# Graph attention: butterfly transfers at fixed steps, loads in order of need, later copies, statistics in three groups

### What does this kernel compute?

```python
def gat_layer(x, adj, W, a_self, a_neigh, b):      # N = 512, H = 8 heads of 64
    feat = jnp.einsum('nf,hfo->hno', x, W)
    attn_self = jnp.einsum('hno,ho->hn', feat, a_self)
    attn_neigh = jnp.einsum('hno,ho->hn', feat, a_neigh)
    e = attn_self[:, :, None] + attn_neigh[:, None, :]
    e = jax.nn.leaky_relu(e, 0.2)
    e = e + -1e10 * (1.0 - adj)[None, :, :]
    alpha = jax.nn.softmax(e, axis=-1)
    out = jnp.einsum('hnm,hmo->hno', alpha, feat) + b[:, None, :]
    out = jnp.transpose(out, (1, 0, 2)).reshape(out.shape[1], -1)
    return jax.nn.elu(out)

def per_graph(x, a):
    h = gat_layer(x, a, W0, a_self0, a_neigh0, b0)
    return gat_layer(h, a, W1, a_self1, a_neigh1, b1)
x = x + jax.vmap(per_graph)(ctx_512, _layernorm(x))   # the adjacency is layernorm(x)
x = x + routed_ffn(_layernorm(x)); x = x + cross_attention(_layernorm(x), ctx_512); x = x + gated_ffn(_layernorm(x))
```

### What does the change do?

The sync queue's order is rewritten: contexts and weights are loaded at set steps, the second layer's turned weights move to it from ScalarE's queue, and a butterfly store and the next load stand at steps 14 and 18 of each 56, with the wait for the landed store before the next load. The butterflies' pieces are shifted by one pair. The copy of the turned sums, the division and the exponential of elu come one step later (18, 20, 21), `low` has two buffers, and the last pair's elu is on VectorE. The first two side copies are on ScalarE. Statistics are in three groups: graph 0, graph 1 (steps 2 and 3), graphs 2 and 3 (steps 38 to 45). The second layer's vectors move from step 5 to 17, the latent product from step 3 to 20 of a segment, the back transpose from 25 to 26.

```diff
-        CHUNKS, ROWS, BACK = (9, 11, 13, 15), 14, 25
+        CHUNKS, ROWS, BACK = (9, 11, 13, 15), 14, 26
-        INVERSE, ROW_COPY, DIVIDE, LOW_EXP = 12, 17, 19, 20
-        SELF, COLS, LATENT = 15, 23, 3
+        INVERSE, ROW_COPY, DIVIDE, LOW_EXP = 12, 18, 20, 21
+        SELF, COLS, LATENT, VECTOR = 15, 23, 20, 17
...
-            if i == 5:
+            if i == VECTOR:
                 found.append(("vector", 1))
...
-        SPREAD = 7
+        PIECES = ((0, 1), (2,), (3,), (4, 5), (6,), (7,), ())
+        SPREAD = len(PIECES)
...
             load_x(0)
+            load_context(1)
             store_scores(0)
             for head in range(NR):
                 load_neighbours(head)
-            load_context(1)
             load_x(1)
-            sp.dma_start(weights[1][:, :, :], d["W1"]).then_inc(w_loaded[1], 16)
-            load_x(2)
-            load_x(3)
-            load_latent(0)
-            load_context(2)
-            sp.wait_ge(side_filled, use_of["vector", 1] + 1)
-            butterflies.load(sp, 0)
-            for i in range(NT, TILES):
+            for i in range(2, TILES):
                 segment, step = i // SEG, i % SEG
+                if i == 6:
+                    sp.dma_start(room[:, :, :], d["W1_turned"]).then_inc(room_loaded, 16)
+                if i == 9:
+                    load_latent(0)
+                if i in (13, 17):
+                    load_x(2 + (i - 13) // 4)
+                if i == 21:
+                    load_context(2)
+                    sp.dma_start(weights[1][:, :, :], d["W1"]).then_inc(w_loaded[1], 16)
+                if i == 25:
+                    sp.wait_ge(side_filled, use_of["vector", 1] + 1)
+                    butterflies.load(sp, 0)
...
-                if i - 7 in (PT * SPREAD, 2 * PT * SPREAD, 3 * PT * SPREAD):
-                    s = (i - 7) // (PT * SPREAD) - 1
-                    butterflies.store(sp, s)
-                    butterflies.load(sp, s + 1)
-            butterflies.store(sp, B - 1)
+                quarter, phase = divmod(i - PT, PT * SPREAD)
+                if quarter and phase == 14:
+                    butterflies.store(sp, quarter - 1)
+                if quarter and phase == 18 and quarter < B:
+                    butterflies.load(sp, quarter)
+            sp.wait_ge(butterflies.stored, 16 * B)
...
             def after_elu(pair):
-                s, at = divmod(pair, SPREAD)
-                for n in range(at + (at > 3), at + (at > 2) + 1):
-                    if s < B:
+                s, at = divmod(pair - 1, SPREAD)
+                if 0 <= s < B:
+                    for n in PIECES[at]:
                         butterflies.step(pool, s, n)
...
-                pe.wait_ge(w_loaded[layer], (96, 32)[layer])
+                if layer:
+                    pe.wait_ge(room_loaded, 16)
+                else:
+                    pe.wait_ge(w_loaded[0], 64)
...
-            root(0, slice(0, NT))
+            root(0, GROUPS[0])
+            act.wait_ge(side_filled, use_of["vector", 0] + 1)
+            act.activation(vectors[0][:, 0, :], side_ps[0][:, 0:2 * GH], ACT.Copy).then_inc(side_free, 1)
+            act.wait_ge(side_filled, use_of["scores", 0] + 1)
+            act.activation(rows_made[:, :], side_ps[1][0:2 * GH, :], ACT.Copy).then_inc(side_free, 1)
...
-                    if pair:
-                        act.wait_ge(elu_ready, pair)
-                    act.activation(low[:, :], side_ps[use_of["rows", pair] % 2][:, :], ACT.Copy
+                    if pair >= 2:
+                        act.wait_ge(elu_ready, pair - 1)
+                    act.activation(low[:, pair % 2, :], side_ps[use_of["rows", pair] % 2][:, :], ACT.Copy
...
+            def last_elu():
+                pair = PAIRS - 1
+                lower, out = low[:, pair % 2, :], head_out[:, pair % 2, :]
+                dve.wait_ge(low_exp, pair + 1)
+                dve.tensor_scalar(lower, lower, 1.0, -1.0, ALU.min, ALU.add).then_inc(mask_step, 1)
+                dve.wait_ge(mask_step, B * MASK_STEPS + 1)
+                dve.wait_ge(elu_ready, pair)
+                dve.tensor_tensor(out, out, lower, ALU.max).then_inc(elu_ready, 1)
...
-                if 2 <= i < 8:
+                if i in (2, 3):
                     statistics(2 * i)
                     statistics(2 * i + 1)
...
+                if 38 <= i < 46:
+                    statistics(i - 30)
...
     def load(self, sp, s):
+        if s:
+            sp.wait_ge(self.stored, 16 * s)
...
     def store(self, sp, s):
         sp.wait_ge(self.butterfly, (self.STEPS + 1) * (s + 1))
         sp.dma_start(self.target[:, :, s * self.COLS:(s + 1) * self.COLS], self.a[:, :, :]).then_inc(self.stored, 16)
-        sp.wait_ge(self.stored, 16 * (s + 1))
```

More of the change, by code:

```diff
@@ L89, in gat_step @@
         hidden_t = sb("g_hidden_t", [P, 2, GP, N])
-        head_out, low = sb("g_head_out", [P, 2, N]), sb("g_low", [P, N])
+        head_out, low = sb("g_head_out", [P, 2, N]), sb("g_low", [P, 2, N])
         mask = sb("g_mask", [P, 2, NT, N])
@@ L114, in gat_step @@
         out_ps = [ps(f"g_out_ps{i}", [P, N]) for i in range(2)]
-        x_loaded, x_rest = sem("g_x_loaded"), sem("g_x_rest")
-        w_loaded = [sem("g_w0_loaded"), sem("g_w1_loaded")]
+        x_loaded = [sem("g_x0_loaded"), sem("g_x1_loaded"), sem("g_x_rest")]
+        w_loaded, room_loaded = [sem("g_w0_loaded"), sem("g_w1_loaded")], sem("g_room_loaded")
+        bias_loaded = sem("g_bias_loaded")
         ctx_loaded = [sem("g_ctx_loaded1"), sem("g_ctx_loaded2"), sem("g_ctx_loaded3")]
@@ L121, in gat_step @@
         stats_done, var_done, std_done = sem("g_stats_done"), sem("g_var_done"), sem("g_std_done")
-        VARIANCE, INVERSE_ROOT = (NT + 1, T + 3), (NT + 2, T + 4)
+        VARIANCE, INVERSE_ROOT = (NT + 1, 2 * NT + 3, T + 5), (NT + 2, 2 * NT + 4, T + 6)
+        GROUPS = (slice(0, NT), slice(NT, 2 * NT), slice(2 * NT, T))
         mask_step = sem("g_mask_step")
@@ L188, in load_x @@
                 sp.dma_start(x_res[:, b * NT:(b + 1) * NT, :], d["x"][b].rearrange("(t p) c -> p t c", p=P)
-                             ).then_inc(x_rest if b else x_loaded, 16)
+                             ).then_inc(x_loaded[min(b, 2)], 16)
             def load_context(g):
@@ L222, in _ @@
                 load_neighbours(head)
-            load_context(1)
             load_x(1)
-            sp.dma_start(weights[1][:, :, :], d["W1"]).then_inc(w_loaded[1], 16)
-            load_x(2)
-            load_x(3)
-            load_latent(0)
-            load_context(2)
-            sp.wait_ge(side_filled, use_of["vector", 1] + 1)
-            butterflies.load(sp, 0)
-            for i in range(NT, TILES):
-                segment, step = i // SEG, i % SEG
+            for i in range(2, TILES):
+                segment, step = i // SEG, i % SEG
+                if i == 6:
[10 more added lines that the diff above has]
+                    butterflies.load(sp, 0)
                 if step == SELF + 5 and segment + 1 < len(SEGMENTS):
                     store_scores(segment + 1)
-                if i % NT == 0 and i // NT + NR - 1 < HEADS:
+                if i >= NT and i % NT == 0 and i // NT + NR - 1 < HEADS:
                     load_neighbours(i // NT + NR - 1)
@@ L257, in elu @@
                 pool.wait_ge(low_exp, pair + 1)
-                pool.tensor_scalar(low[:, :], low[:, :], 1.0, -1.0, ALU.min, ALU.add).then_inc(low_ready, 1)
+                pool.tensor_scalar(low[:, pair % 2, :], low[:, pair % 2, :], 1.0, -1.0, ALU.min, ALU.add).then_inc(low_ready, 1)
                 pool.tensor_scalar(head_out[:, pair % 2, :], head_out[:, pair % 2, :], 0.0, None, ALU.max
@@ L261, in elu @@
                 pool.wait_ge(low_ready, 2 * pair + 2)
-                pool.tensor_tensor(target, head_out[:, pair % 2, :], low[:, :], ALU.add).then_inc(elu_ready, 1)
+                pool.tensor_tensor(target, head_out[:, pair % 2, :], low[:, pair % 2, :], ALU.add).then_inc(elu_ready, 1)
             def after_elu(pair):
-                s, at = divmod(pair, SPREAD)
-                for n in range(at + (at > 3), at + (at > 2) + 1):
-                    if s < B:
+                s, at = divmod(pair - 1, SPREAD)
+                if 0 <= s < B:
+                    for n in PIECES[at]:
                         butterflies.step(pool, s, n)
@@ L278, in _ @@
                     after_elu(pair - 1)
-            elu(PAIRS - 1)
         @block.tensor
@@ L331, in feature @@
                 if c == 0:
+                    if layer and t == 0:
+                        pe.wait_ge(w_loaded[1], 16)
                     if segment == 0:
@@ L434, in _ @@
                 act.dma_start(bias[:, i, :], d[name].rearrange("h o -> (h o)").partition_broadcast(P)
-                              ).then_inc(w_loaded[0], 16)
-            act.dma_start(room[:, :, :], d["W1_turned"]).then_inc(w_loaded[1], 16)
+                              ).then_inc(bias_loaded, 16)
             def root(group, tiles):
@@ L460, in _ @@
```

(31 more changed lines are left out.)

### Where does the old version spend its time?

The page is one execution under the profiler, slowest core; times in us unless marked ns, Lnnn a source line. Parts: engine busy times, 40 slices in busy tenths (PEclk is TensorE's granted clock), DMA queues, the critical chain, the costliest instruction groups (busy, mean ns, idle before and its releaser), DMA issues. The chain is left out here.

```text
span 2129.0 us, 25212 instructions
## 1 busy us (share of the span) xinstructions
PE 1877.9 (88%) x8708; PEld 1349.0 (63%) x8708; DVE 1328.1 (62%) x2717; ACT 988.2 (46%) x2082; POOL 829.7 (39%) x556
## 2 busy tenths in 40 slices
PE   4897868798489489999999999999679999999998
PEld 3443434344264467778888888888347777777776
DVE  6985979578632267777777777777553434333343
ACT  3885868588350255555555555555231211212121
POOL 0355546556200054555565565555112222222222
PEclk7898989899699599999999999999889999999999
DMA  5213121211540545555545554542100000000002
GB/s 187 79 48 89 44 86 52 69 48 46 193 158 6 170 128 159 172 155 165 162 119 164 162 147 136 162 134 89 46 0 30 28 18 30 15 30 16 30 1 79
DMA packets 83053, 194.56 MB, mean 91 GB/s; under 512 B 9456, under 2 KB 35312, under 8 KB 77168
## 3 DMA queue, kind: packets, MB, share of 16 engines
q1 hardware_dynamic: 80128, 183.18, 28.7%
q10 hardware_dynamic: 2800, 9.77, 1.3%
HBM read 115.58 MB, written 27.00 MB: 67 GB/s over the span
## 5 line engine op out<-in xcount | busy, mean ns | idle before, releaser
L1238 POOL TENSOR_SCALAR x_expo<-x_expo,x_rsums 128x512 f32<-128x512 f32 x256 | 400.0, 1570 | 347.7 <-DVE x_rsums L1482 346.9
L1388 ACT ACTIVATE x_expo<-x_score_ps,x_neg_max 128x512 f32<-128x512 f32 x256 | 176.3, 689 | 208.4 <-DVE x_neg_max L1477 208.3
L1691 POOL TENSOR_TENSOR f_z_low<-f_z,f_z_high 128x512 fp32r<-128x512 f32 x64 | 83.2, 1300 | 455.9 <-ACT f_z_high L1818 455.9
L363 PEld LDWEIGHTS g_turn_ps<-ident,g_expo 128*128 128x128 f32 x1024 | 118.4, 148 | 222.9 <-DVE g_probs_t L567 188.5
L363 PE MATMUL g_turn_ps<-ident,g_expo 128*128 128x128 f32 x1024 | 170.2, 293 | 97.5 <-DVE g_probs_t L567 95.3
L1893 DVE SCALAR_TENSOR_TENSOR f_z<-f_up_ps,f_scale_now,f_silu 128x512 f32<-128x512 f32 x64 | 48.0, 750 | 303.6 <-PE f_up_ps L1742 295.2
L620 DVE CUSTOM_DVE_ANT_0 g_expo<-g_relu_ps,g_mask 128x512 f32<-128x512 f32 x256 | 174.0, 680 | 75.9 <-ACT g_relu_ps L452 75.7
L1528 DVE TENSOR_TENSOR x_probs_low<-x_turn_ps,x_probs_high 128x512 fp32r<-128x512 f32 x256 | 176.5, 689 | 62.8 <-ACT x_probs_high L1421 62.1
L458 ACT ACTIVATE g_expo<-g_expo,g_neg_max 128x512 f32<-128x512 f32 x256 | 182.7, 713 | 48.4 <-DVE g_neg_max L620 47.9
L452 ACT ACTIVATE g_relu_ps<-g_neigh,g_self_cols 128x512 f32<-128x512 f32 x256 | 172.5, 674 | 54.7 <-DMA g_neigh<-score_rows 41.8
L1325 PE MATMUL x_out_ps<-x_o_now,x_latent_high 128*128 128x512 f32 x512 | 191.6, 415 | 4.3 <-DVE x_res L1542 2.3
(11 more groups left out here) (212 smaller groups left out, 4138.3 us busy)
## 6 DMA issues: line engine op xcount, KB each, us to landing
x_k_stack<-x_k_made SPq DMA_DIRECT2D x128, 256.0 KB, 4.7
x_o_now<-o_split SPq DMA_DIRECT2D x24, 1024.0 KB, 4.8
g_neigh<-score_rows SPq DMA_DIRECT2D x64, 256.0 KB, 3.3
x_q_stack<-x_q_made SPq DMA_DIRECT2D x128, 128.0 KB, 2.4
x_w_now<-w_split SPq DMA_DIRECT2D x24, 640.0 KB, 4.2
o_split<-x_o_now SPq DMA_DIRECT2D x8, 1024.0 KB, 7.9
f_raw<-in_up_gate SPq DMA_DIRECT2D x16, 512.0 KB, 3.6
w_split<-x_w_now SPq DMA_DIRECT2D x8, 640.0 KB, 4.3
```

Of the source, the lines that this page charges most:

```text
L363: last = pe.transpose(turn_ps[i % 2][:, c * P:(c + 1) * P], expo[:, i % NE, c * P:(c + 1) * P], ident[:, :])
L1238: pool.tensor_scalar(expo[:, n % NE, :], expo[:, n % NE, :], rsums[:, n % 8:n % 8 + 1], None, ALU.mult).then_inc(probs_ready, 1)
L1388: act.activation(expo[:, n % NE, :], score_ps[n % 2][:, :], ACT.Exp, bias=neg_max[:, n % 8:n % 8 + 1], accum_out=sums[:, n % 8:n % 8 + 1]) ...
```

### How long did it take before?

| what | value |
|---|---|
| median of 3 runs | 2127.91 us (2126.29 to 2131.15) |
| the profiled execution | 2130.77 us, span 2129.0 us |
| TensorE matmul busy | 1877.9 us (88%) |
| VectorE busy | 1328.1 us (62%) |
| ScalarE busy | 988.2 us (46%) |
| GpSimd busy | 829.7 us (39%) |
| last residual sum of the graph attention starts at | 550.66 us |

### What was predicted before the run?

No engine was taken to be full: engines pass 256 tiles in fixed steps, so a ScalarE wait holds up all. Gains of 34 + 12 + 11 + 8 = 65 us gave 2063 us, range 2042 to 2085.

### What happened to the run time?

Faster: a run takes 3.3% less time than it did.

| | before | after |
|---|---|---|
| median | 2127.8 us (2126.29 to 2131.15) | 2056.87 us (2055.26 to 2060.05) |
| profiled execution, span | 2129.0 us | 2055.7 us |
| last residual sum of the graph attention starts at | 550.66 us | 478.48 us |
| VectorE busy from 60 to 460 us | 319.95 us of 400 (80%) | 366.94 us of 400 (92%) |

The ratio is 0.9666 (95% interval 0.965 to 0.9683): the kernel is 71 us faster. The graph attention ends 550.66 - 478.48 = 72.2 us earlier, so all of the gain lies there.

The account below looks back on a forecast made before the run.

Parts of the forecast that it names:

- the butterfly transfers: Graph attention, sync queue: ScalarE's three row-load waits, 41.8 us, should go; counted as 34 us because ScalarE catches up afterwards.
- the row copy: Graph attention: copy waits 38.2 us for transposes; one step later they should be there, VectorE and TensorE near full: 12 us.
- the start: Start of graph attention: 7 us from VectorE's statistics wait, 4 us from earlier copies and no wait for bias loads.
- the tail: End of graph attention: GpSimd elu of 1.93, 1.49 and 1.26 us and a 4.9 us buffer wait: 8 us.
- The step that failed: After the row-load waits ScalarE catches up at about 1.3 us a tile, mean nearer 2: 34 us, not 42.
- VectorE's wait for x: Start: statistics stop VectorE for 7.0 us until 35.5 us because three loads of x are wanted at once: 7 us.
- earlier copies on ScalarE: Start: earlier copies, together with no wait for the bias loads, give 4 us more.
- the wait for the bias loads: Start, 11.05 us before the first matmul: its removal, together with earlier copies, gives 4 us.
- 4.9 us wait on the one buffer: Tail: the row copy waits 4.9 us for an elu; the second buffer removes it, part of the 8 us.
- The bad case: Graph attention: butterflies unfinished, queue holds row loads, moved vectors stall first pair, late copies lengthen chains: near 2135 us; slower 0.03.

### Why was the prediction right, and where a term was off?

The forecast was 2063 us, made of four gains: 34 us at the butterfly transfers, 12 at the row copy, 11 at the start, 8 at the tail. The time is 2056.87 us against 2127.8, ratio 0.9666 (0.965 to 0.9683). Measured by undoing each part in the changed kernel, in the start of the graph attention's last residual sum: 46.4, 11.1, 8.9 and 6.05 us, which add up to 72.4 us where the two traces differ by 72.2. By the ratios of the medians they are 49, 10, 8.5 and 3.8 us, 71 us in sum, so the closer fit of the traces is partly luck. The forecast's four terms missed in both directions, the first 12 us too small and the others 5 us too large in sum, and part of why the total came within 6 us is that these offset each other.

**The main cause is the sync queue.** A store of a butterfly slice (a quarter of the transformed down weights) stood in it ahead of the load of the neighbour rows that ScalarE needed 12 tiles on, and waited first for GpSimd and then for its own landing. ScalarE stood still three times, 41.8 us in all. With these transfers alone moved (the store 15 steps later, the landing wait just before the next load, the butterflies' pieces one pair later) the kernel before went to 2084.16 us, 46 us faster; with them alone put back, the changed kernel went to 2108.9 us, and 45 us of waits for rows came back.

**Both holds count.** With only the landing wait moved away from the store, the kernel before took 2112.09 us and its waits for rows fell from 41.8 to 24.8 us. The other 24.8 us went when the store was moved too. It still waits for GpSimd in its new place, but for 3.1, 3.4 and 1.4 us where it had waited 28.8, 25.7 and 30.7 us, and the row loads that ScalarE needs next stand ahead of it.

**The step that failed: that ScalarE would catch up after each wait, so that 41.8 us of waits would be worth 34.** No such discount was there. With the transfers alone changed, the stretch from tile 72 to tile 208, which holds all three waits, became 41.8 us shorter, as much as the waits; with them alone put back in the changed kernel, 45.2 us of waits cost 46.4 us. The tiles at 1.3 us each that the forecast saw behind a wait are real, but that is the ordinary pace: from tile 77 to tile 81 they come every 1.32 us behind the first wait, and every 1.32 us in the kernel that does not have the wait. The mean is nearer 2 us because of longer gaps in between, and these stayed too (behind tile 81, 5.56 us with the wait and 3.84 without).

**The row copy was sized well (12 us forecast, 10 to 11 measured), for the reason given.** The forecast took the copy of the turned sums one step later to be worth less than its wait, since VectorE and TensorE would then be near full. With the old steps put back the changed kernel took 2069.0 us. The copy's wait is 38.8 us there and 17.3 with the new steps, and half of the difference came out as time. From 60 to 460 us VectorE is busy 88% with the old steps and 92% with the new, TensorE 89% and 91%, and new waits took the place of the old ones: ScalarE for VectorE 43.5 us instead of 33.2, VectorE for the turned tiles 23.4 instead of 8.8.

**The start was a little too large (11 us forecast).** With the old load order and two groups of statistics put back the changed kernel took 2067.78 us, 8.9 us more by its trace. The forecast counted 7 us for VectorE's wait for x and 4 us for earlier copies on ScalarE. The 4 us are not an amount of their own: with these copies and the old load order the first tile was 4.4 us early and the ninth 1.0 us, because VectorE then stood 10.35 us for x. Nor was the wait for the bias loads worth much: the first matmul started at 10.18 us in place of 11.05. The reason given for the 7 us, that three loads of x are wanted at once, is what the landings show: with the old grouping the first of the three landed at 26.5 us and the last at 34.4, and the statistics began at 34.54; with the second group cut to one graph, its x landed at 25.5 us and they began at 25.55.

**The tail was smaller than the forecast (8 us, measured 6.05).** With the last elu on GpSimd and the one buffer put back the changed kernel took 2063.04 us. The term counted the whole 4.9 us wait on the one buffer beside the GpSimd elu. In the changed kernel the last product itself is the limit there (VectorE waits 2.79 us for it before the divide), and the divide starts only 1.95 us earlier than with the one buffer. The three GpSimd operations of 1.93, 1.49 and 1.26 us became two on VectorE of 0.43 and 0.69 us.

**The bad case came only in its first part.** It was that the butterflies would not be finished at the new step either, that the queue would hold the row loads, and that the kernel would end near 2135 us. The butterflies were indeed not finished: each store came out 0.02 to 0.03 us behind GpSimd's last piece (158.75 us and 158.77 for the first). But the queue had waited at most 3.4 us for it at the three places, with row loads under way, and ScalarE no longer waited for rows there.

### What carries over to other kernels?

The sync queue passed every wait on to all that stood behind it: put a store where its data is ready by then, put the wait for its landing just before what needs it, and issue what the critical engine wants next ahead of both. In this pipeline of fixed steps three stalls of 13 to 15 us were worth their full length. The short ones, 38.8 us in 18 places, gave half of what was taken off them, because the next busiest engine, VectorE, was near full. An engine that started 4.4 us earlier kept 1.0 us of it, because its next input was bound to a load: move the load, or ask for less of it at once.

### What did the runs show of the hardware that was not expected?

The same 32 matmuls of 128 x 16 took 6.85 us at step 5 and 4.25 us at step 17. The granted clock over these stretches was 0.50, the 1.2 GHz level, before and 0.86 on the mean after, a mixture of the 1.2 and the 2.4 GHz level. In the 17.9 us ahead of the first TensorE had mostly stood waiting (6.5 us busy, from 30.0 to 47.9 us); in the 17.9 us ahead of the second it had been busy for 17.0 us. With only the loads, statistics and these matmuls put back, they took 6.85 us again. So this work, moved from a slack stretch into a busy one, was cheaper than its old duration said.

GpSimd took 4.55 us for the multiplication of a 128 x 2048 tile by the scale, repeated over it. The Trainium skill, "GPSIMD Engine Reference", section "3.1 Elementwise — side-by-side cycle accounting", gives 4497 ns for a float32 tensor_tensor add of 2048 elements. The traces agree: the multiplications of the kernel before and of the changed one took 4.53 to 4.57 us. This instruction is the last thing before each slice's store: all four stores of the changed kernel came out 0.02 to 0.03 us behind its end.
